# Single-core conditioned transformer block: the start of attention gets unused matrix products, strewn small products, and the second batch's first projections in unit 1

### What does this kernel compute?

```python
# B=8, S=512, D=256, 16 heads of 16, F=1024, everything float32
xn = layernorm(x, ln1_w, ln1_b)
shift_a, scale_a = split(t_emb @ wt_attn + bt_attn)      # t_emb is [8, 256]
xn = xn * (1 + scale_a[:, None, :]) + shift_a[:, None, :]
q, k, v = heads(xn @ wq + bq), heads(xn @ wk + bk), heads(xn @ wv + bv)
attn = softmax(einsum('bhqd,bhkd->bhqk', q, k) / sqrt(16))
x = x + (merge(einsum('bhqk,bhkd->bhqd', attn, v)) @ wo + bo)
xn = layernorm(x, ln2_w, ln2_b)
shift_f, scale_f = split(t_emb @ wt_ffn + bt_ffn)
xn = xn * (1 + scale_f[:, None, :]) + shift_f[:, None, :]
x = x + (gelu(xn @ w1 + b1) @ w2 + b2)
```

### What was edited?

Five unused products (128x128 against 128x512, into a bank that nothing has filled yet) run just before the first score, and one more behind each of the first 24 tiles. Nothing reads them; the first shifted score waits for their count. The modulation's eight products are no longer one bundle: one stands at each even tile of unit 0. The value bias's four stand at tiles 0, 2, 4 and 6 of unit 1, and go to another bank. VectorE takes both results in unit 1. For batch 1 alone, the row transposes move to tiles 0 and 4 of unit 1, and the first q and k projections to tiles 8 and 12 of unit 1 (before: tiles 8 and 12 of unit 2). GpSimd places batch 0's values where it did the feed-forward modulation, and does that modulation later.

```diff
--- before.py
+++ after.py
@@ -143,6 +143,8 @@
         mlp_in, bc_in, qk_rows_in = sem("mlp_in"), sem("bc_in"), sem("qk_rows_in")
         ident_zero, ident_ok, consts_ok = sem("ident_zero"), sem("ident_ok"), sem("consts_ok")
         rows_turned, cols_ok, mod_mm, mod_step = sem("rows_turned"), sem("cols_ok"), sem("mod_mm"), sem("mod_step")
+        unused_ok = sem("unused_ok")
+        value_bias_mm = sem("value_bias_mm")
         hidden_mm, hidden_rows_ok = sem("hidden_mm"), sem("hidden_rows_ok")
         rows_perm, v_ones_ok = sem("rows_perm"), sem("v_ones_ok")
         bias_mm, bias_ok, v_bias_ok = sem("bias_mm"), sem("bias_ok"), sem("v_bias_ok")
@@ -213,6 +215,14 @@
             m = TILES * unit + t
             return next(k for k in range(1, 5) if shifted_bank(0, (m - k) // TILES % UB, (m - k) % TILES)
                         is shifted_bank(0, unit, t))
+
+        def rows_at(i):
+
+            return ((1, 0), (1, 4)) if isinstance(i, int) and i == 0 else ((1, 8), (1, 12))
+
+        def next_at(i):
+
+            return ((1, 8), (1, 12)) if isinstance(i, int) and i == 0 else ((2, 8), (2, 12))
 
         def steps(i):
 
@@ -462,7 +472,7 @@
             normalise(1)
             split_qk(0, 2)
             split_qk(0, 3)
-            ffn_modulation()
+            place_values(0)
             pool.wait_ge(mlp_hi_ok, 2)
             pool.tensor_tensor(w1_lo[:, :, :], w1_raw, w1_hi[:, :, :].bitcast(F32), ALU.subtract).then_inc(mlp_lo_ok, 1)
             pool.tensor_tensor(w2_lo[:, :, :], w2_raw, w2_hi[:, :, :].bitcast(F32), ALU.subtract).then_inc(mlp_lo_ok, 1)
@@ -479,7 +489,10 @@
                     if isinstance(i, int) and i == 0:
                         pool.wait_ge(bc_in, 32)
                     add_bo(i)
-                    place_values(i)
+                    if isinstance(i, int) and i == 0:
+                        ffn_modulation()
+                    else:
+                        place_values(i)
                 if live(i + 1, B):
                     split_qk(i + 1, 0)
                     split_qk(i + 1, 1)
@@ -624,10 +637,10 @@
                             if (g, t) in ((1, 0), (1, 4)) and not (isinstance(i, int) and i == 0):
                                 take_v(i, t // G)
                         if live(i + 1, B):
-                            if (g, t) in ((1, 8), (1, 12)):
-                                take_x(i + 1, int((g, t) == (1, 12)))
-                            if (g, t) in ((2, 8), (2, 12)):
-                                take_qk(i + 1, int((g, t) == (2, 12)))
+                            if (g, t) in rows_at(i):
+                                take_x(i + 1, rows_at(i).index((g, t)))
+                            if (g, t) in next_at(i):
+                                take_qk(i + 1, next_at(i).index((g, t)))
                         if live(i - 1, B) and (g, t) in ((3, 0), (3, 8)):
                             take_attn(i - 1, int((g, t) == (3, 8)))
                         if not live(i, B) and (g, t) in ((0, 12), (1, 4)):
@@ -790,7 +803,7 @@
                 def column(name, count):
                     return vec_cols[:, at[name]:at[name] + count, None].to_broadcast([P, count, B])
 
-                dve.wait_ge(mod_mm, 1)
+                dve.wait_ge(mod_mm, 2 * C * C)
                 add_modulation_bias(0, scores[0], 0)
                 dve.wait_ge(mod_step, 1)
                 dve.tensor_scalar(mod[:, 0, C:2 * C, :], mod[:, 0, C:2 * C, :], 1.0, None, ALU.add).then_inc(mod_step, 1)
@@ -821,7 +834,7 @@
                 dve.tensor_copy(hidden_sb[:, S * n:S * n + S], (scores[0], scores[2])[n][0:B, :]).then_inc(hidden_rows_ok, 1)
 
             def take_b1():
-                dve.wait_ge(bias_mm, 3)
+                dve.wait_ge(bias_mm, 2)
                 dve.tensor_tensor(b1_eff[:, :, :], scores[0][:, 0:FT * B].rearrange("p (n b) -> p n b", b=B),
                                   vec_cols[:, at["b1"]:at["b1"] + FT, None].to_broadcast([P, FT, B]),
                                   ALU.add).then_inc(bias_ok, 1)
@@ -853,8 +866,8 @@
             mean_variance(1, stats_ok)
 
             def take_value_bias():
-                dve.wait_ge(bias_mm, 2)
-                dve.tensor_tensor(v_bias[:, :, :], pv[:, VB:VB + C * B].rearrange("p (n b) -> p n b", b=B),
+                dve.wait_ge(value_bias_mm, C * C)
+                dve.tensor_tensor(v_bias[:, :, :], shifted[0][:, VB:VB + C * B].rearrange("p (n b) -> p n b", b=B),
                                   vec_cols[:, at["bv"]:at["bv"] + C, None].to_broadcast([P, C, B]),
                                   ALU.add).then_inc(bias_ok, 1)
 
@@ -873,10 +886,10 @@
                                               negate=True).then_inc(max_ok, 1)
 
                         if isinstance(i, int) and i == 0:
-                            if (g, t) == (0, 5):
-                                dve.wait_ge(mod_mm, 2)
+                            if (g, t) == (1, 1):
+                                dve.wait_ge(mod_mm, 4 * C * C)
                                 add_modulation_bias(1, pv, MOD)
-                            if (g, t) == (0, 11):
+                            if (g, t) == (1, 2 * C * C):
                                 take_value_bias()
                         if t == 2 and live(s - 1, UNITS):
                             take_max(s - 1, g)
@@ -890,8 +903,8 @@
                             if (g, t) == (0, 7):
                                 mean_variance(i + 1, stats_ok)
                         if live(i + 1, B):
-                            if (g, t) in ((1, 9), (1, 13)):
-                                take_x(i + 1, int((g, t) == (1, 13)))
+                            if (g, t - 1) in rows_at(i):
+                                take_x(i + 1, rows_at(i).index((g, t - 1)))
                         if live(i - 1, B):
                             if (g, t) in ((3, 1), (3, 9)):
                                 take_attn(i - 1, int((g, t) == (3, 9)))
@@ -981,6 +994,9 @@
             ALL = slice(None)
             xm, am = (xm_hi, xm_lo), (at_hi, at_lo)
 
+            MODULATION = [(m, c) for m in range(2 * C) for c in range(C)]
+            VALUE_BIAS = [(m, c) for m in range(C) for c in range(C)]
+
             def keep_warm(count):
 
                 for _ in range(count):
@@ -1066,6 +1082,8 @@
                          else 64 * i + 32 * (g // 2))
                 if t == 3 and not live(i, B):
                     wait(pe, max_ok, TILES * UNITS)
+                if t == 0 and isinstance(u, int) and u == 0:
+                    pe.wait_ge(unused_ok, AHEAD + 3 * TILES // 2)
                 if live(i, B):
                     wait(pe, exp_ok, TILES * u + t + 1 - shifted_age(slot, t))
                 elif g == 0 and t < 4:
@@ -1077,6 +1095,14 @@
                 pe.matmul(shifted_bank(i, slot, t)[:, :], k_stack[rows, slot, pair, P * kt:P * kt + P],
                           q_stack[rows, slot, pair, :], start=True, stop=True).then_inc(shifted_ok, 1)
 
+            AHEAD = 5
+
+            def unused_products(count):
+
+                for _ in range(count):
+                    pe.matmul(shifted[1][:, :].rearrange("p (c d) -> p c d", c=C), wqkv["q"][0][:, 0, 0:P],
+                              wqkv["k"][0][:, :, :], start=True, stop=True).then_inc(unused_ok, 1)
+
             def batch(i):
                 for g in range(steps(i)):
                     s = UB * i + g
@@ -1086,13 +1112,15 @@
                                 score_matmul(i, g, t, s)
                             if not score and live(s - LAG, UNITS):
                                 shifted_matmul(i, g, t, s - LAG)
+                        if isinstance(i, int) and i == 0 and TILES * g + t < 3 * TILES // 2:
+                            unused_products(1)
 
                         if isinstance(i, int) and i == 0:
-                            if (g, t) == (0, 4):
-                                modulation(1, pv, MOD)
-                            if (g, t) == (0, 10):
-                                value_bias()
-                            if (g, t) == (1, 0):
+                            if g == 0 and t % 2 == 0:
+                                modulation(1, pv, MOD, MODULATION[t // 2:t // 2 + 1])
+                            if g == 1 and t % 2 == 0 and t < 2 * C * C:
+                                value_bias(*VALUE_BIAS[t // 2])
+                            if (g, t) == (2, 0):
                                 pe.wait_ge(v_next_ok, 2)
                                 pe.wait_ge(w_lo_ok, 2)
                                 pe.wait_ge(bias_ok, 2)
@@ -1163,17 +1191,17 @@
                         wait(pe, v_next_ok, 2 * i + 1)
                         project_v(i, 1)
                 if live(i + 1, B):
-                    if (g, t) == (1, 8):
+                    if (g, t) == rows_at(i)[0]:
                         wait(pe, v_next_ok, 2 * i + 2)
                         turn_x(i + 1, 0)
-                    if (g, t) == (1, 12):
```

(35 more changed lines are left out.)

### What does the profiler show before the change?

The page is one execution under the profiler, slowest core; times in us unless marked ns, Lnnn a source line. Parts: engine busy times, 40 slices in busy tenths (PEclk is TensorE's granted clock), DMA queues, the critical chain, the costliest instruction groups (busy, mean ns, idle before and its releaser), DMA issues.

```text
span 711.2 us, 13953 instructions
## 1 busy us (share of the span) xinstructions
PE 685.9 (96%) x4269; PEld 414.5 (58%) x4269; DVE 480.6 (68%) x902; ACT 448.5 (63%) x857; POOL 276.4 (39%) x247
## 2 busy tenths in 40 slices
PE   8899999999999999999999999999999999999997
PEld 7644354444444444445444444433388999999996
DVE  4487978888888797887888878787234355535410
ACT  3325777677768767777776877776854554455442
POOL 6582072052225207306213421300065466655653
PEclk9857999999999999999999999999999999999999
DMA  5745321222112221222212221110000000000001
GB/s 194 197 89 190 83 55 47 53 60 67 47 45 58 65 57 45 48 64 57 56 45 49 67 64 47 46 47 3 1 1 1 30 31 29 0 29 29 29 0 60
DMA packets 25144, 38.94 MB, mean 55 GB/s; under 512 B 6646, under 2 KB 10012, under 8 KB 25116
## 3 DMA queue, kind: packets, MB, share of 16 engines
q1 hardware_dynamic: 22812, 32.55, 18.0%
q10 hardware_dynamic: 2304, 6.03, 2.3%
HBM read 8.67 MB, written 4.19 MB: 18 GB/s over the span
## 4 chain that ended last, share of the span: by engine, by line
PE 80%; DVE 12%; issue 5%; ACT 1%; POOL 1%; SPq 1%; DVEq 0%; DMA 0%; POOLq 0%; ACTq 0%
PE work L974 13%; PE pv L1041 13%; PE scores L974 13%; PE shifted L1077 12%; PE scores L1059 9%; DVE neg_max L872 8%; PE shifted L1284 6%; PE pv L1284 3%; PE scores L1284 3%; PE work L1030 2%; PE scores L987 1%; PE work L992 1%; DVE stats L724 1%; DVE resid L762 1%; PE work L1013 1%
## 5 line engine op out<-in xcount | busy, mean ns | idle before, releaser
L872 DVE TENSOR_REDUCE neg_max<-scores 128x1 f32<-128x512 f32 x512 | 328.2, 682 | 84.5 <-PE scores L1059 82.3
L607 ACT ACTIVATE probs<-shifted 128x512 f32<-128x512 f32 x504 | 279.6, 599 | 77.6 <-PE shifted L1077 75.0
L1059 PE MATMUL scores<-k_stack,q_stack 48*128 48x512 f32 x512 | 201.9, 475 | 13.1 <-DVE neg_max L872 11.2
L1077 PE MATMUL shifted<-q_stack,k_stack 50*128 50x512 f32 x504 | 195.3, 459 | 0.1
L1077 PEld LDWEIGHTS shifted<-q_stack,k_stack 50*128 50x128 f32 x504 | 80.8, 186 | 126.3 <-ACT probs L607 106.1
L1041 PE MATMUL pv<-probs,v_ones 128*32 128x512 f32 x1024 | 137.3, 608 | 0.3 <-ACT probs L607 0.2
L502 POOL TENSOR_TENSOR q_stack<-probs,q_stack 128x512 fp32r<-128x512 f32 x64 | 82.8, 1298 | 102.8 <-ACT probs L701 97.7
L1059 PEld LDWEIGHTS scores<-k_stack,q_stack 48*128 48x128 f32 x512 | 82.7, 192 | 36.3 <-DVE neg_max L872 32.0
L698 ACT ACTIVATE q_stack<-scores,b_now 128x512 fp32r<-128x512 f32 x64 | 44.1, 690 | 86.8 <-PE scores L974 86.8
L367 POOL TENSOR_TENSOR rstd<-mean_var,eps 128x4 f32<-128x4 f32 x16 | 3.2, 201 | 168.6 <-DVE mean_var L730 168.6
L739 DVE TENSOR_SCALAR xhat<-resid,mean_var,rstd 128x256 f32 (+1 forms) x36 | 36.6, 1079 | 25.0 <-POOL rstd L369 25.0
(11 more groups left out here) (202 smaller groups left out, 1133.6 us busy)
## 6 DMA issues: line engine op xcount, KB each, us to landing
q_stack<-q_hi SPq DMA_DIRECT2D x128, 64.0 KB, 2.2
k_stack<-k_hi SPq DMA_DIRECT2D x124, 64.0 KB, 2.2
q_stack<-q_lo SPq DMA_DIRECT2D x64, 64.0 KB, 2.2
k_stack<-k_lo SPq DMA_DIRECT2D x64, 64.0 KB, 2.2
out_dram<-resid ACTq DMA_DIRECT2D x8, 512.0 KB, 2.6
resid<-in_x_dram SPq DMA_DIRECT2D x1, 3072.0 KB, 10.2
probs<-in_L_cond_w_dram SPq DMA_DIRECT2D x2, 1024.0 KB, 7.2
resid<-in_x_dram ACTq DMA_DIRECT2D x1, 512.0 KB, 3.6
```

The costliest lines, as they stand in the source:

```text
L607: act.activation(probs[:, kt % 2, h, :], bank[:, :], ACT.Exp, scale=float(HD) ** -0.5).then_inc(exp_ok, 1)
L872: dve.tensor_reduce(neg_max[:, g % 2, col:col + 1], score_bank(g, t)[:, :], AX.X, ALU.max, negate=True).then_inc(max_ok, 1)
L1059: pe.matmul(score_bank(g, t)[:, :], q_stack[rows, g, pair, P * qt:P * qt + P], k_stack[rows, g, pair, :], start=True, stop=True).then_inc( ...
L1077: pe.matmul(shifted_bank(i, slot, t)[:, :], k_stack[rows, slot, pair, P * kt:P * kt + P], q_stack[rows, slot, pair, :], start=True, stop=T ...
```

### How fast was the old version?

| what | value |
|---|---|
| median of 3 runs (lowest to highest) | 712.92 us (712.64 to 713.15) |
| profiled execution: its own time / its span | 713.03 us / 711.2 us |
| mean granted TensorE clock | 0.976 |
| TensorE busy | 685.9 us (96%) |
| VectorE / ScalarE / GpSimd busy | 480.6 us (68%) / 448.5 us (63%) / 276.4 us (39%) |
| chain that ended last: TensorE / VectorE / issue | 80% / 12% / 5% |
| first maximum of unit 0 begins | 27.47 us |
| first shifted score (unit 2 begins) | 53.84 us |

### What did the forecast say?

VectorE's maxima were taken to set the pace in units 0 and 1. Fill 7.3 us less 1.5 for a wait, plus 4.8 in unit 2, made 10.6 us, 702.3 us; 1.2 off for the clock gave 703.5 us, range 700.5 to 709.0.

### Faster or slower?

The edit cost 2.3% of the run time.

The changed kernel took 728.85 us (median of 4 runs, 726.73 to 732.29) against 712.78 us: the ratio is 1.023, with a 95% interval of 1.0196 to 1.0264. It is slower by 16 us. The profiled execution took 732.29 us, its span is 730.5 us, and the mean granted clock fell from 0.976 to 0.965.

A forecast was written before the change was run, and what follows sets the result against it.

The forecast's parts named there:

- a gain in the fill: Units 0 and 1: from 27.5 to 48.8 us against 56.1 us before, 7.3 us less; 5.8 us after a new wait.
- Step 1: Fill, units 0 and 1: unused products before and among the scores keep the clock at 1.00 for most of it.
- Step 2: Units 0 and 1: VectorE's maxima, 0.61 us each, set the pace; 32 maxima take 19.5 us, other VectorE work about 1.8.
- Step 3: Units 0 and 1: strewn small products hide behind the maxima, ending VectorE's standstills of 3.54 and 1.62 us.
- A new wait for unit 1's operands: End of unit 0, near 37.3 us: transfers filling unit 1's operands still run at 38 to 39 us; costs some 1.5 us.
- its gain of 7.3 us: Units 0 and 1: maxima and other VectorE work end at 48.8 us instead of 56.1 us, 7.3 us less.
- Step 4: Unit 2: without the 0.50 clock and the projections, 11.8 us like unit 3 instead of 16.6, a gain of 4.8 us.
- the slack in unit 1: Unit 1: the moved projections fit beside the maxima.
- The way to the other side: Fill: clock falls and stays at 0.50, unused products and projections lie on TensorE's path; about 718 us; slower 0.09.

### Why was the prediction wrong?

Forecast were 703.5 us, in a range of 700.5 to 709.0 us, by a gain in the fill and one in unit 2. The kernel took 728.85 us.

**The main cause.** The unused products cost 16.4 us when they alone are added to the kernel before (729.14 against 712.76 us), and the changed kernel without them takes 713.01 us. They stand as 128-row products between scores of 48 rows. From one kind to the other the weight load does not overlap the product before it: at the lower clock the loader stood still for 0.44 us, about as long as that product's 512 columns take, and then loaded for 0.28 us, so every score and every unused product took 0.72 us from start to start. A tile of one score and one unused product takes 1.44 us, and the maxima that had set the pace at 0.61 us waited 0.76 or 0.98 us each. Units 0 and 1 went from 26.9 to 45.6 us. What shows that it is the meeting of 128 and 48 rows: with the 24 products of the fill on 48 rows, on the half that the score beside them leaves free, a score and an unused product started 0.01 us apart, and the time was 716.39 us, 12.5 us less for as many products and columns, although the clock was at 0.50 there too. And the same 128-row product behind another of its kind started 0.25 us after it at the full clock, so neither its operands nor its bank are the reason. The Trainium skill says in "TensorEngine Tiling (Array Packing)", Key Properties, that a change of the tiling mode, other than a change of the tile, drains TensorE. The timelines here agree, if 48 and 128 rows stand for two modes (the rows of the profile name the rows and not the mode), with 0.72 us between the two kinds against 0.43 us from one 128-row product to the next at the lower clock, and 0.43 against 0.23 us at the full clock.

**Step 1: the clock would stay at 1.00 in the fill. It did not.** It fell at 31 to 32 us and stood at 0.50 until the first projections, from 66 us on. The forecast had set the fall of the clock beside a standstill of TensorE just before the first score, from 26 to 27 us. The unused products filled that standstill, and the clock fell 2 us later all the same, so the standstill alone did not explain it. TensorE counted as busy for all of the 34 us at 0.50, so the busy column says nothing about it: what TensorE did before the fall, and while the clock stayed low, was to alternate between the two kinds, one product every 0.43 us before the fall and every 0.72 us after it, where the same 512 columns took 0.43 us in the projections at the lower clock. That the clock stays with more of them was shown by a second unused product behind the first in each tile: the clock was 1.00 through units 0 and 1, and the time 717.18 us, 11.7 us faster with 24 products more.

**Step 2: the unused products would hide behind the maxima. This is the step that failed most.** The forecast gave them no price at the full clock and 0.43 us at the lower one. 0.43 us is what 128-row products take one behind another. The price where they stood was 0.43 us at 1.00 and 0.72 us at 0.50, and the scores beside them rose to the same. Even where the clock held, with two per tile, a pair of tiles took 2.30 us where the maxima need 1.2, and units 0 and 1 took 35.4 us. With one per tile at the full clock, a score and an unused product would take 0.86 us against 0.61 us for a maximum; that is 6 us over 24 tiles, an estimate from these rows. So the forecast could not have come true with the clock either; the lost clock only makes the loss larger.

**Step 3: strewing the small products would give back the 3.54 and 1.62 us in which VectorE stood still behind the two bundles. Right in direction, over-sized.** Strewing alone gave 1.1 us (711.63 us; ratio 0.9971 to 0.999). In its trace units 0 and 1 were 2.1 us shorter, and the first score 1.0 us later. The clock is at 0.50 there too, and each small product has 128 rows between scores of 48: from it to the next score the trace has 0.52 us, for 8 columns. The halts come back as 0.28 us per four tiles, and at the seam of units 0 and 1 the maxima waited 0.74 and 0.56 us. A new wait for unit 1's operands had been forecast there, at 1.5 us; 0.64 us of waiting for the transfer were seen with strewing alone. In the changed kernel no wait for them shows. The forecast's sum for the fill also began too high: it counted the 32 maxima before as ending at 56.1 us, and by VectorE's timeline the 32nd ends near 55.5 us, which makes its gain of 7.3 us 6.7 us.

**Step 4: unit 2 would shrink from 16.6 to 11.8 us without its projections. Less than half of it came, and it was paid for in unit 1.** Two kernels without unused products differ only in where batch 1's transposes and projections stand. The moved work made units 0 and 1 3.4 us longer and units 2 and 3 together 2.2 us shorter; by the medians moving cost 1.4 us (713.01 against 711.63). The forecast had both the slack in unit 1 and the full clock in unit 2. The first was not there at 0.50, where six projection products held the scores back for 2.8 us. The second went wrong in a way that had not been thought of: the clock came back with the projections, now in unit 1, and fell again in unit 2, where they no longer stood (0.50 from 60 to 68 us without unused products, from 76 to 88 us in the changed kernel). In the kernel before they stand in unit 2, and the clock rose with them and stayed. The traces show this going together in each kernel where the projections were moved, which does not yet make it the cause. Whether the gaps at the head of unit 2 or its 48- and 50-row products make the clock fall was not tried.

**The way to the other side.** The prediction named a slower outcome, with the clock low in the whole fill, at 718 us. Its condition came true, and its price was 11 us too small. Its own terms do not give 718: 24 products of 0.43 us and two sets of projections of 2.6 us, less 3 us in unit 2, are 12.5 us, or 725.4 us. The term that was too small is that of the unused products. By themselves they cost 16.4 us, where 24 of 0.43 us are 10.3 us, because each took 0.72 us and slowed the score beside it. Moving the projections cost 1.4 us, where the terms for it, 5.2 us less 3 us, are 2.2 us.

Of the loss, then, 15.8 us are the unused products in the changed kernel, and 0.25 us all the rest (713.01 against 712.76 us): 1.1 us won by strewing and 1.4 us lost by moving. How the 15.8 us divide between the exposed loads and the lost clock can't be said as a sum, since no kernel with one unused product per tile kept the clock; the one that kept it had two.

### What carries over to other kernels?

A filler product is priced by its neighbours: read the start-to-start time in the trace between the two shapes that will alternate, not the time of the filler in a run of its own kind. If the products around it use half of the rows, put the filler on the other half; there 24 of them cost 3.4 us in all instead of 15.8 (and did not hold the clock). And before dense work is moved out of a stage, see whether the clock came back with it there.

### What was not expected of the hardware?

- With 512 columns, a change between 48 and 128 rows takes 0.43 us from start to start at the full clock and 0.72 us at half of it, in either direction, against 0.23 and 0.43 us between 128-row products with new weights each.
- A TensorE that counts as busy for 34 us without a gap can stay at the 0.50 clock for all of it.
- More useless work made the kernel faster by 11.7 us (728.85 to 717.18), and the clock stayed at 1.00 through units 0 and 1.
- The five unused products just before the first score cost next to nothing, as they ran while the score's operands were on their way. From the start of the last value projection to the first score it is 1.37 to 1.38 us in the four kernels with them, and 1.30 to 1.33 us in the three without.
